# A last graph product in two halves of the nodes, and a weight transpose one fold later

**Trace summary.** The page is one execution under the profiler, slowest core; times in us unless marked ns, Lnnn a source line. Parts: engine busy times, 40 slices in busy tenths (PEclk is TensorE's granted clock), DMA queues, the critical chain, the costliest instruction groups (busy, mean ns, idle before and its releaser), DMA issues.

```text
span 282.4 us, 4037 instructions
## 1 busy us (share of the span) xinstructions
PE 267.2 (95%) x1633; PEld 147.8 (52%) x1633; DVE 129.1 (46%) x228; ACT 86.3 (31%) x158; POOL 107.7 (38%) x97
## 2 busy tenths in 40 slices
PE   7888999999999999999999999999999999999980
PEld 7664575464656556456365344443664644545340
DVE  1427854747400003047766567668510100346662
ACT  2451483452330312234244242232230110122230
POOL 0513737569420000021842634689810000037642
PEclk9999999999999999999999999999999999999996
DMA  7999762300105231200001101100000000000022
GB/s 238 407 354 369 266 224 116 150 2 0 38 27 198 53 135 49 100 2 0 0 2 37 37 2 38 37 2 0 0 2 0 3 0 0 0 2 0 2 71 78
DMA packets 7218, 21.49 MB, mean 76 GB/s; under 512 B 672, under 2 KB 4832, under 8 KB 5408
## 3 DMA queue, kind: packets, MB, share of 16 engines
q1 hardware_dynamic: 6944, 20.97, 20.0%
q0 software_dynamic: 256, 0.26, 0.5%
HBM read 19.14 MB, written 2.10 MB: 75 GB/s over the span
## 4 chain that ended last, share of the span: by engine, by line
PE 85%; DMA 5%; POOL 3%; ACT 3%; issue 2%; DVE 1%; SPq 1%; POOLq 1%
PE pt L377 57%; PE folded L398 13%; PE turned L335 7%; DMA b_sb<-in_L_gnn_bias_dram 3%; PE turned L384 3%; PE folded L393 3%; DMA a_rows<-in_adj_dram 3%; ACT at L482 2%; POOL rstd L729 1%; PE folded L384 1%; PE turned L410 1%; PE folded L335 1%; POOLq L80 1%; POOL w_sb L710 0%; POOL w_sb L712 0%
## 5 line engine op out<-in xcount | busy, mean ns | idle before, releaser
L729 POOL TENSOR_TENSOR rstd<-var_eps,minus_half 128x8 f32<-128x8 f32 x32 | 52.1, 1641 | 146.0 <-DVE var_eps L609 146.0
L377 PE MATMUL pt<-at,z 128*64 128x512 f32 x384 | 85.3, 595 | 0.0
L490 ACT ACTIVATE pt_sb<-pt 128x512 f32<-128x512 f32 x48 | 28.7, 597 | 136.6 <-PE pt L377 136.4
L377 PE MATMUL pt<-at,xf 128*64 128x512 f32 x256 | 57.5, 595 | 0.0
L377 PEld LDWEIGHTS pt<-at,z 128*64 128x64 f32 x384 | 26.6, 137 | 49.3 <-issue 48.0
L627 DVE TENSOR_TENSOR z<-turned,inv_sum 128x512 f32<-128x512 f32 x16 | 11.1, 691 | 73.1 <-PE turned L384 73.1
L617 DVE TENSOR_TENSOR xf<-y,rstd 128x512 f32<-128x512 f32 x32 | 27.9, 873 | 29.8 <-POOL rstd L729 29.8
L377 PEld LDWEIGHTS pt<-at,xf 128*64 128x64 f32 x256 | 18.0, 137 | 31.9 <-issue 31.3
L482 ACT ACTIVATE at<-turned 128x512 f32<-128x512 f32 x44 | 25.3, 594 | 20.8 <-PE turned L335 13.1
L377 PE MATMUL pt<-at,centred 128*64 128x512 f32 x128 | 29.1, 595 | 1.5 <-ACT at L482 1.5
L335 PEld LDWEIGHTS turned<-ident,a_rows 128*128 128x128 f32 x176 | 23.9, 208 | 11.4 <-issue 11.4
(11 more groups left out here) (77 smaller groups left out, 202.3 us busy)
## 6 DMA issues: line engine op xcount, KB each, us to landing
a_rows<-in_adj_dram SPq DMA_DIRECT2D x14, 1024.0 KB, 6.6
a_rows<-in_adj_dram SPq DMA_DIRECT2D x4, 512.0 KB, 5.7
centred<-in_x_dram SPq DMA_DIRECT2D x8, 256.0 KB, 4.8
out_dram<-xf SPq DMA_DIRECT2D x8, 256.0 KB, 2.1
w_sb<-in_L_gnn_weight_dram POOLq DMA_DIRECT2D x2, 64.0 KB, 6.5
b_sb<-in_L_gnn_bias_dram POOLq DMA_DIRECT2D x2, 32.0 KB, 7.5
w_rows<-in_L_gnn_W_dram POOLq DMA_DIRECT2D x2, 16.0 KB, 5.3
w_sb<-in_L_gnn_weight_dram POOLq DMA_DIRECT2D x2, 16.0 KB, 6.6
```

What stands on the lines that cost most here:

```text
L377: last = nc.tensor.matmul(pt[n % 2][g * feat:(g + 1) * feat, :], source[:, g * tiles + c, :], at[q % AT_SLOTS][:, g, c, :], start=(c == 0) ...
L490: nc.scalar.activation(pt_sb[n % 2][:, :], pt[n % 2][:, :], ACT.Copy).then_inc(pt_copied, 1)
L729: nc.gpsimd.tensor_tensor(cols_of(rstd, q), cols_of(var_eps, q), minus_half[:, :], ALU.pow)\
```

**Starting point.**

| | before |
|---|---|
| time, median of 3 runs | 284.33 us (284.05 to 285.84) |
| the profiled execution: time, span | 284.23 us, 282.4 us |
| granted TensorE clock, mean | 0.991 |
| PE busy | 267.2 us (95%) |
| DVE, ACT, POOL busy | 129.1, 86.3, 107.7 us |
| chain that ended last, by engine | PE 85%, DMA 5%, POOL 3%, ACT 3%, issue 2%, DVE 1% |
| a store of a pair, issue to landing | 2.1 us |

**Reference program.**

```python
x = _layernorm(x + matmul(adj / clip(sum(adj, axis=2), 1), x))              # mean
x = _layernorm(x + einsum('bnf,of->bno', einsum('bnm,bmf->bnf', adj, x), W)) # linear
d = sum(adj, axis=-1) ** -0.5
L = eye - d[:, :, None] * adj * d[:, None, :]                               # Chebyshev, orders 0 to 3
x = _layernorm(x + sum_k(T_k(L) @ x @ weight[k]) + bias)
x = _layernorm(x + adj @ (x @ weight3) + bias3)                             # conv
```

**Patch.** CONV of pair 7 leaves the loop over the sections. Its product is computed in two halves of 256 nodes, each in a `pt` bank of its own; each half has its own copy, fold (the second one into the `folded` bank of pair 6), residual, square, variance, root, normalisation and two stores, one per graph. Independently, the transpose of `w1` moves from ahead of fold(MEAN, 0) to ahead of fold(MEAN, 1), uses bank `pt[0]` instead of `pt[1]`, and VectorE's `set_up_weights` and GpSimd's `set_up_folds` stand later in their programs.

```diff
+LAST = SECTIONS[-1][0]
...
+            def store_half(q, h):
+                sp.wait_ge(norm_done, norm_count(*LAST) + h)
+                there = out_view[q].rearrange("p g (t f) -> p g t f", f=feat)
+                for g in range(2):
+                    sp.dma_start(there[:, g, 2 * h:2 * h + 2, :], half_of(xf[q % SLOTS], h)[:, g, :, :])\
+                        .then_inc(stored[q % SLOTS], 16)
...
-            for q in range(pairs):
+            for q in range(pairs - 1):
                 store(q)
+            for h in range(2):
+                store_half(LAST[1], h)
...
-            pe.wait_ge(weights_loaded, 16 * 8)
-            nc.tensor.transpose(pt[1][:, 0:feat], w1_rows[:, :], ident[0:feat, 0:feat]).then_inc(w1_turned, 1)
             fold(MEAN, 0)
-            pe.wait_ge(w1_copied, 1)
             product(MEAN, 1)
             for job in range(16, 24):
                 turn(job)
+            pe.wait_ge(pt_copied, 1)
+            pe.wait_ge(weights_loaded, 16 * 8)
+            nc.tensor.transpose(pt[0][:, 0:feat], w1_rows[:, :], ident[0:feat, 0:feat]).then_inc(w1_turned, 1)
             fold(MEAN, 1)
+            pe.wait_ge(w1_copied, 1)
             product(MEAN, 2)
...
+            def last_product(s, q, h):
+                n = PRODUCTS.index((s, q))
+                pe.wait_ge(pt_copied, n - 1 + h)
+                pe.wait_ge(norm_done, norm_count(CHEB2, q))
+                half = slice(h * nodes // 2, (h + 1) * nodes // 2)
+                for c in range(tiles):
+                    for g in range(2):
+                        last = nc.tensor.matmul(pt[(n + h) % 2][g * feat:(g + 1) * feat, 0:nodes // 2],
+                                                xf[q % SLOTS][:, g * tiles + c, :], at[q % AT_SLOTS][:, g, c, half],
+                                                start=(c == 0), stop=(c == tiles - 1))
+                last.then_inc(product_done, 1)
...
+            def last_fold(s, q, h):
+                n = PRODUCTS.index((s, q))
+                pe.wait_ge(pt_copied, n + 1 + h)
+                if h == 1:
+                    pe.wait_ge(y_done, norm_count(CONV, q - 1))
...
+            for h in range(2):
+                last_product(*LAST, h)
+            for h in range(2):
+                last_fold(*LAST, h)
...
+            def last_copy(s, q, h):
+                n = PRODUCTS.index((s, q))
+                act.wait_ge(product_done, n + 1 + h)
+                act.wait_ge(fold_done, n - 1 + h)
+                nc.scalar.activation(pt_sb[(n + h) % 2][:, 0:nodes // 2], pt[(n + h) % 2][:, 0:nodes // 2], ACT.Copy)\
+                    .then_inc(pt_copied, 1)
...
             take_turned(10)
             take_turned(13)
-            set_up_weights()
             add_mean(0)
             sum_feat(2)
             centre(2)
             take_turned(18)
             take_turned(21)
             sum_squares(MEAN, 0)
+            set_up_weights()
             add_mean(1)
...
+            def last_residual(s, q, h):
...
+                nc.vector.tensor_tensor(half_of(y[q % 2], h), half_bank(folded[(q - h) % SLOTS]),
+                                        half_of(xb[q % SLOTS], h), ALU.add).then_inc(y_done, 1)
...
+            for h in range(2):
+                last_residual(*LAST, h)
+            for h in range(2):
+                last_variance(*LAST, h)
+            for h in range(2):
+                last_normalise(*LAST, h)
...
-            set_up_folds()
             for q in range(3):
                 root_var(MEAN, q)
                 root(q)
+                if q == 0:
+                    set_up_folds()
+
+            def last_root(s, q, h):
+                pool.wait_ge(variance_done, norm_count(s, q) + h)
+                nc.gpsimd.tensor_tensor(half_cols(rstd, q, h), half_cols(var_eps, q, h),
+                                        minus_half[:, 0:tiles].rearrange("p (g t) -> p g t", g=2), ALU.pow)\
+                    .then_inc(rstd_done, 1)
```

More of the change, by code:

```diff
@@ L181, in resnorm_kernel, with half_of, half_cols, half_bank @@
         biased_done = sem("biased_done")
+        def half_of(t, h):
+            return graphs_of(t)[:, :, 2 * h:2 * h + 2, :]
+        def half_cols(t, q, h):
+            return cols_of(t, q).rearrange("p (g t) -> p g t", g=2)[:, :, 2 * h:2 * h + 2]
+        def half_bank(b):
+            return b[:, 0:nodes // 2].rearrange("p (t g f) -> p g t f", g=2, f=feat)
         def product_count(s, q):
@@ L314, in _ @@
             load_a(15)
-            for q in range(pairs):
+            for q in range(pairs - 1):
                 store(q)
+            for h in range(2):
+                store_half(LAST[1], h)
             for k in range(SLOTS):
-                sp.wait_ge(stored[k], 16 * pairs // SLOTS)
+                sp.wait_ge(stored[k], 16 * (5 if k == LAST[1] % SLOTS else 2))
         @block.tensor
@@ L460, in _ @@
             fold(MEAN, 2)
-            for section, jobs in zip(SECTIONS, JOBS):
+            def last_product(s, q, h):
[14 more added lines that the diff above has]
+                    pe.wait_ge(y_done, norm_count(CONV, q - 1))
+                for t in range(tiles // 2):
+                    for half in range(2):
+                        own = slice(half * feat, (half + 1) * feat)
+                        last = nc.tensor.matmul(folded[(q - h) % SLOTS][own, t * P:(t + 1) * P],
+                                                pt_sb[(n + h) % 2][:, t * P + half * feat:t * P + (half + 1) * feat],
+                                                fold_3[:, :], start=(t == 0), stop=(t == 1), skip_group_check=True)
+                last.then_inc(fold_done, 1)
+            for section, jobs in zip(SECTIONS[:-1], JOBS):
                 for step in section:
@@ L526, in _, with last_square @@
             square_y(MEAN, 2)
-            for section, jobs in zip(SECTIONS, JOBS):
+            def last_copy(s, q, h):
[4 more added lines that the diff above has]
+                    .then_inc(pt_copied, 1)
+            def last_square(s, q, h):
+                act.wait_ge(y_done, norm_count(s, q) + h)
+                nc.scalar.activation(half_of(square[q % 2][:, :, 0:feat], h), half_of(y[q % 2], h), ACT.Square,
+                                     scale=feat ** -0.5).then_inc(squared, 1)
+            for section, jobs in zip(SECTIONS[:-1], JOBS):
                 for step in section:
@@ L541, in _ @@
                     square_y(*section[-1])
+            for h in range(2):
+                last_copy(*LAST, h)
+            for h in range(2):
+                last_square(*LAST, h)
         @block.vector
@@ L639, in set_up_weights @@
                 dve.wait_ge(weights_loaded, 16 * 8)
-                nc.vector.tensor_copy(w1_sb[:, :], pt[1][:, 0:feat]).then_inc(w1_copied, 1)
+                nc.vector.tensor_copy(w1_sb[:, :], pt[0][:, 0:feat]).then_inc(w1_copied, 1)
                 nc.vector.tensor_reduce(w_sum[:, 0:4], w2_sb[:, :, :], AX.X, ALU.add).then_inc(sums_done, 1)
@@ L679, in _, with last_variance, last_normalise @@
             normalise(MEAN, 2)
-            for n, section in enumerate(SECTIONS):
+            def last_residual(s, q, h):
+                dve.wait_ge(fold_done, product_count(s, q) + h)
+                dve.wait_ge(norm_done, y_before(s, q))
+                dve.wait_ge(biased_done, bias_count(CHEB2, q))
+                nc.vector.tensor_tensor(half_of(y[q % 2], h), half_bank(folded[(q - h) % SLOTS]),
+                                        half_of(xb[q % SLOTS], h), ALU.add).then_inc(y_done, 1)
+            def last_variance(s, q, h):
+                dve.wait_ge(squared, norm_count(s, q) + h)
+                nc.vector.tensor_reduce(half_cols(var_eps, q, h), half_of(square[q % 2], h), AX.X, ALU.add)\
+                    .then_inc(variance_done, 1)
+            def last_normalise(s, q, h):
+                dve.wait_ge(rstd_done, norm_count(s, q) + h)
+                nc.vector.tensor_tensor(half_of(xf[q % SLOTS], h), half_of(y[q % 2], h),
+                                        half_cols(rstd, q, h).unsqueeze(3).broadcast_to([P, 2, 2, feat]), ALU.mult)\
+                    .then_inc(norm_done, 1)
+            for n, section in enumerate(SECTIONS[:-1]):
                 for step in section:
@@ L773, in _ @@
                 root(q)
-            for section in SECTIONS:
+                if q == 0:
[5 more added lines that the diff above has]
+                    .then_inc(rstd_done, 1)
+            for section in SECTIONS[:-1]:
                 for step in section:
@@ L785, in _ @@
                         add_bias(*step)
+            for h in range(2):
+                last_root(*LAST, h)
 _INS = ['x', 'adj', 'L1_gnn_W', 'L2_gnn_weight', 'L2_gnn_bias', 'L3_gnn_weight', 'L3_gnn_bias']
```

**Outcome.** The edit saved 1.5% of the run time.

| | before | after |
|---|---|---|
| time, median of 4 runs | 285.08 us (284.05 to 285.98) | 280.60 us (280.43 to 280.88) |
| ratio, with its 95% interval | | 0.9845 (0.9801 to 0.9888) |
| the profiled execution: time, span | 284.23, 282.4 us | 280.88, 279.1 us |
| granted TensorE clock of that execution | 0.991 | 0.996 |
| PE busy | 267.2 us | 267.3 us |

What follows compares the result with a forecast made beforehand. The prediction took TensorE, busy for 95% of the span, as the bound. From 284.33 us it took 2.6 off at the start and 0.45 at the end, giving 281.3 us, range 280.6 to 282.6.

Steps and rivals of the forecast that it cites:

- The second product begins 2.75 us earlier: Start, TensorE: with w1's transpose one fold later, product(MEAN, 1) begins near 20.55 us instead of 23.30, about 2.75 us earlier.
- The set-up of the weights on VectorE costs 0.15 us later: Start, VectorE: the set-up, some 2.1 us ahead of add_mean(1), moves copies of jobs 26 and 29 back; 0.15 us off.
- Everything behind shifts with it, since it is TensorE's work: From the start to the last product: all later work is TensorE's and shifts earlier by 2.6 us.
- The halved product and folds bring nothing, because the normalisation of the pair before holds VectorE: End: pair 6's normalisation holds VectorE until 275.3 us and the residual follows without a gap; earlier folds gain nothing.
- The halved chain gains 0.76 us, the root costs by column: End: a 4-column root takes about 0.95 us against 1.64 for 8; second normalisation at 279.0 us instead of 279.76.
- The second store gives 0.3 us back: End: the last half is stored by two transfers, each issued in 0.37 us, losing about 0.3 us of the gain.
- The wait costs its own length and nothing more: Start, TensorE's 2.67 us wait for the last bias: the forecast's sum holds no term for the clock.

**Why the prediction came out as it did.**

The main cause of the measured outcome is that TensorE, busy for 95% of the span, no longer stands still near 20 us: before, both it and VectorE waited for the last bias ahead of the second product, 2.67 us on TensorE. With the changes of the start alone the kernel took 281.67 us, 2.35 less than the nine runs of the kernel before that had a mean granted clock of 0.990 or 0.991 (283.8 to 284.8 us, median 284.02), and its span was 2.4 us shorter. The halved end gave the smaller part: 0.76 us in the span. Together that is 3.3 us of span (282.4 to 279.1), where 3.05 had been forecast. The medians fell by more, 4.5 us, and the other 1.2 us are not in these terms: they go with TensorE's clock, which was lower in most runs of the kernel before.

280.60 us were measured where 281.3 had been forecast, at the very edge of the range (280.6 to 282.6), and there is luck in how near the figure came. The sum started from 284.33 us, the middle of three runs, which lies where the runs at the higher clock lie. From the median of the four runs that the result is compared with, 285.08, the same terms give 282.0, and the miss is 1.4 us.

- *The second product begins 2.75 us earlier.* It began 2.54 us earlier (20.76 instead of 23.30). The wait is gone as forecast, and the product begins 0.09 us behind the last copy it needs, as good as the 0.06 forecast. But that copy itself ended at 20.67 in this profile and at 20.49 in the one before: the missing 0.2 us are a difference between the two executions ahead of the wait.
- *The set-up of the weights on VectorE costs 0.15 us later.* It cost nothing: the last product still began 2.53 us earlier. That VectorE's set-up had to move as well is no side matter. With the early wait narrowed to `w1`'s own loads and the set-up left where it was, the second product began at 20.90 us, but TensorE then waited 1.35 us for a late copy of VectorE, and the kernel took 283.08 us; with the set-up moved too and the transpose still in its old place it took 281.66. The gain of the start came because both engines were freed, not because the transpose came later.
- *Everything behind shifts with it, since it is TensorE's work.* Right: 2.54 us at 20 us, 2.53 us at 267 us.
- *The halved product and folds bring nothing, because the normalisation of the pair before holds VectorE.* Right: with product, copy and fold whole again and only the steps behind them halved the kernel took 280.77 us against 280.60, and the residual began 0.60 to 0.62 us after that normalisation had begun, in both of them and in the kernel before.
- *The halved chain gains 0.76 us, the root costs by column.* Right in kind, 0.09 too much: a root of 4 columns took 1.01 us (estimated 0.95), one of 8 1.64, and the chain from the residual to the last normalisation's end fell by 0.67 us.
- *The second store gives 0.3 us back.* This term was mis-sized: it gave nothing back. The second issue did cost its 0.4 us (issues of 0.33 to 0.43 us, the last at 277.0), but the term left out that the smaller transfer lands sooner: a store of 64 KB landed in 1.6 us where one of 256 KB took 2.1. So the stretch behind the last normalisation became 0.09 us shorter, from 2.64 to 2.55. That is 0.39 us better than forecast, and the chain was 0.09 worse; together they make 0.76 us at the end where 0.45 had been forecast. The Trainium skill, "DMA: Bandwidth & Descriptors", section "Anatomy of one DMA — SWDGE (gpsimd) path", splits the time of a transfer on GpSimd's path into a fixed part of about 2.0 us and one that grows with the bytes. The two sizes here, which went by SyncE's queue, differ in that sense too, but 1.6 us in all is below that fixed part.
- *The wait costs its own length and nothing more.* This was assumed and not said: the forecast put the clock at nothing without a reason. This is where the medians part from the traces: the medians fell by 4.48 us, the spans by 3.3. Of 32 runs of the kernel before only nine, at a mean granted clock of 0.990 or 0.991, lie near 284.0 us; the other 23, at 0.981 to 0.987, have a median of 285.91. With 2.35 us of the wait filled by transposes that nobody reads, eleven of twelve runs were at 0.989 or more and between 283.7 and 284.8 us, though no product began earlier. In the one profile of the kernel before the clock stayed at 1.00 through the wait and fell only behind the last matmul: that matmul ended at 275.15, and in the microsecond from 277 on the mean was 0.57. So at that other place it fell less than 2.9 us after TensorE had stopped. With the wait stretched to 6.49 us the profile showed the clock at 0.50 from the end of the wait into the product, which took 5.69 us instead of 3.65. The kernels without the wait had clocks of 0.989 to 0.996. The Trainium skill, "TensorE: Matmul & The Clock Gate", section "HAM oscillation — how this bites in real kernels", tells of this pattern, a wait for a load between bursts of matmuls after which the next burst starts at the lower level; by that rule the time lost is more than the wait, and the long wait here agrees with 2.6 us on top of it.

What stays open: no profile of the unchanged kernel caught a run at the lower clock, so that its 1.9 us are lost at this very place is inferred from the filled wait and from the longer one, and not seen in a trace of that kernel itself. Nor do the runs show why the clock falls in some executions and not in others. That one of the twelve runs with the filled wait still took 287.56 us at 0.986 is not explained. The pair with the lengthened wait was meant to part idling from the landing of the load and did not, since the loads landed later than planned and left 2.89 us idle in the filled one: 290.70 us with the wait idle, 290.42 with part of it filled.

**What to carry to other kernels.**

When the bottleneck engine waits for a load early on, look for the other engines that wait for the same one: taking the wait off TensorE alone gave 0.9 us here, taking it off VectorE as well 2.4. Price an idle stretch of TensorE in the middle of a busy kernel by its length and by the clock that may fall behind it, and read the clock of every run before trusting one profile, which may hold the good case. Halving a tail pays only behind the point at which its first engine is free: the steps behind that point gave 0.8 us, the halved product ahead of it nothing.

**What the runs showed of the hardware.**

- TensorE's clock fell to 0.50 in the middle of the kernel in two profiles: between 24 and 26 us on the trace's clock, where TensorE had stopped at 19.7 us, and between 25 and 27 us, where it had stopped at 23.4 us for 2.9 us. The profiled run of the kernel before kept 1.00 through its 2.67 us, and that of the kernel with only the end halved through 2.85 us, while most of that kernel's other runs have a lower mean clock.
- Behind the last matmul the clock fell at different distances: with the last product whole and the steps behind it halved the matmul ended at 272.55 us and the mean of 274 to 275 us was 0.66; in the changed kernel it ended at 271.99 and the clock was still 1.00 at 277.
- GpSimd's power of 128x4 took 1.01 us and of 128x8 1.64 us: by an estimate from these two about 0.16 us for each column over some 0.4 us, while a multiply of 128x8 took 0.25 us.
- Two more small loads on GpSimd's queue, issued behind eight others while the large loads were running, landed only at 26.2 us, where the last of the eight had landed at 22.5 us in the kernel without them.
